# Dividing fifteen expert tiles eight and seven between two stretches of a transformer kernel

### What is the reference?

```python
x = x + _L0_attn_ref(xn, ...) + _L0_ffn_ref(xn, ...)
...
logits = xf @ gate_w + gate_b
top_w, top_i = jax.lax.top_k(logits, K)            # E = 8 experts, K = 2
...
for e in range(E):
    h = gelu(xf @ w1[e] + b1[e])                   # 128 -> 512
    out = out + combine[:, e:e+1] * (h @ w2[e] + b2[e])
shared = gelu(xf @ ws1 + bs1) @ ws2 + bs2
```

### What was edited?

Tiles 0 to 7 have their first products after the global loop, and tiles 8 to 14 after the local loop. The first eight second products stand in the local loop, from step 10 on, and the other seven in the next global loop. Two groups of tiles, in place of one, are transposed in the global loop (steps 33 and 36), the other two in the local loop. The copies that empty the result bank move: group 0 from step 19 to step 15 of the local loop, group 1 to its step 23, groups 2 and 3 in the next global loop to steps 18 and 29. The stores of groups 0 and 1 follow one another.

```diff
-A_..., A_TILES = ..., 34
-A_SECONDS = {2: 4, 4: 5, 6: 6, 8: 7, 13: 8, 15: 9, 17: 10, 19: 11, 23: 12, 25: 13, 27: 14}
+A_..., A_TILES = ..., (33, 36)
+A_SECONDS = {4: 8, 7: 9, 13: 10, 15: 11, 19: 12, 23: 13, 27: 14}
...
-B_SECONDS = {11: 0, 13: 1, 15: 2, 17: 3}
+B_SECONDS = {10: 0, 11: 1, 12: 2, 13: 3, 15: 4, 17: 5, 19: 6, 21: 7}
...
-AB_USES = [("shared", 0, 0, HC), ("hid", 0, 0, 4)]
+AB_USES = [("shared", 0, 0, HC), ("hid", 0, 0, 8)]
...
-BA_USES = [("hid", 0, 4, 2), ("hid", 0, 6, 2), ("tiles", 0, 3, 1), ("hid", 0, 8, NT - 8)]
+BA_USES = [("hid", 0, 8, NT - 8)]
...
 # VectorE, segment_a
-                    if has(m) and i == 11:
-                        y_copy(m, 1)
...
-                    if has(m) and i == 20:
+                    if has(m) and i == 18:
                         y_copy(m, 2)
...
-                    if has(m) and i == 28:
+                    if has(m) and i == 29:
                         y_copy(m, 3)
...
-                    if has(s) and i == 36:
+                    if has(s) and i == 35:
                         tiles_low(s, 0)
+                    if has(s) and i == 38:
+                        tiles_low(s, 1)
...
 # VectorE, segment_b (in a step, the divide and the rope stack stand ahead of these)
-                    if has(s) and i == 19:
-                        y_copy(s, 0)
                     if has(s + 1) and i == 20:
                         count_choices(s + 1)
+                    if has(s) and i == 15:
+                        y_copy(s, 0)
                     if has(s) and i == 21:
-                        tiles_low(s, 1)
+                        tiles_low(s, 2)
                     if has(s) and i == 23:
-                        tiles_low(s, 2)
+                        tiles_low(s, 3)
+                    if has(s) and i == 23:
+                        y_copy(s, 1)
...
-                if has(s):
-                    tiles_low(s, 3)
...
 # TensorE, end of segment_a
-                    hidden(s, 2)
-                    hidden(s, 3)
+                    for n in range(2, 8):
+                        hidden(s, n)
...
 # TensorE, end of segment_b (the attention's products between the tiles stay)
-                    hidden(s, 4)
-                    hidden(s, 5)
+                    hidden(s, 8)
+                    hidden(s, 9)
...
-                    turn_tiles(s, 3)
-                    hidden(s, 8)
-                    hidden(s, 9)
+                    hidden(s, 12)
+                    hidden(s, 13)
```

More of the change, by code:

```diff
@@ L119 @@
 A_RANKS, A_TURN_Y2, A_PROJECT_L, A_TURN_L1, A_LOGITS, A_VALUES = 0, 1, 3, 10, 12, 14
-A_HEADS, A_ROT, A_L_RANKS, A_CWT, A_TILES = (19, 21), (24, 28), 27, 30, 34
-A_SECONDS = {2: 4, 4: 5, 6: 6, 8: 7, 13: 8, 15: 9, 17: 10, 19: 11, 23: 12, 25: 13, 27: 14}
+A_HEADS, A_ROT, A_L_RANKS, A_CWT, A_TILES = (19, 21), (24, 28), 27, 30, (33, 36)
+A_SECONDS = {4: 8, 7: 9, 13: 10, 15: 11, 19: 12, 23: 13, 27: 14}
 B_SCORES, B_TURN_PROBS, B_PV = (0, 2, 4, 6), (3, 5, 7, 9), (6, 8, 10, 12)
@@ L130 @@
           A_ROT[0]: [("rot", -2, 0, 2)], A_ROT[1]: [("rot", -2, 2, 2)], A_L_RANKS: [("l_ranks", -2, 0, 1)], A_CWT: [("cwT", 0, 0, 1)],
-          A_TILES: [("tiles", 0, 0, 1)]}
-AB_USES = [("shared", 0, 0, HC), ("hid", 0, 0, 4)]
+          A_TILES[0]: [("tiles", 0, 0, 1)], A_TILES[1]: [("tiles", 0, 1, 1)]}
+AB_USES = [("shared", 0, 0, HC), ("hid", 0, 0, 8)]
 B_USES = {B_TURN_X: [("xnT", 1, 0, 1)], B_PROJECT_G: [("proj_g", 1, 0, 2)], B_HEADS[0]: [("heads_g", 1, 0, 2)], B_HEADS[1]: [("heads_g", 1, 2, 2)],
-          B_TILES[0]: [("tiles", 0, 1, 1)], B_TILES[1]: [("tiles", 0, 2, 1)]}
+          B_TILES[0]: [("tiles", 0, 2, 1)], B_TILES[1]: [("tiles", 0, 3, 1)]}
 for _name, _steps in (("l_scores", B_SCORES), ("prT", B_TURN_PROBS), ("l_pv", B_PV)):
@@ L519, in _ @@
             for k in range(-1, seqs + 2):
-                if has(k - 1):
-                    store_y(k - 1, 1)
                 if has(k):
@@ L543, in _ @@
                     store_y(k, 0)
+                    store_y(k, 1)
                 if has(k - 2):
@@ L742, in segment_a @@
                         evac.inc(nc.scalar.activation(cwT[:, :], b[0:E + 1, :], ACT.Copy))
-                    if has(s) and i == A_TILES:
+                    if has(s) and i in A_TILES:
+                        g = A_TILES.index(i)
                         act.wait_ge(xn_lo.sem, xn_lo.at(s, 1))
-                        tiles_copy(s, 0)
+                        act.wait_ge(xs_low.sem, xs_low.at(s, g))
+                        tiles_copy(s, g)
                 if has(s):
@@ L749, in segment_a @@
                         gelu_shared(s, c)
-                    for n in GROUPS[0]:
+                    for n in range(8):
                         gelu_tile(s, n)
@@ L768, in segment_b @@
                         if has(s):
-                            act.wait_ge(xs_low.sem, xs_low.at(s, 1))
+                            act.wait_ge(xs_low.sem, xs_low.at(s, 2))
                         xnT_sb.inc(nc.scalar.activation(xnT[:, :], u[:, :], ACT.Copy))
@@ L782, in segment_b @@
                     if has(s) and i in B_TILES:
-                        g = 1 + B_TILES.index(i)
-                        if g == 1:
+                        g = 2 + B_TILES.index(i)
+                        if g == 2:
+                            act.wait_ge(xs_low.sem, xs_low.at(s, g))
                             if has(s + 1):
@@ L811, in segment_b @@
                 if has(s):
[L812 to L815, removed]
                     for n in range(8, NT):
@@ L1646, in segment_a @@
                         turn_weights(s)
-                    if has(s) and i == A_TILES:
-                        turn_tiles(s, 0)
+                    if has(s) and i in A_TILES:
+                        turn_tiles(s, A_TILES.index(i))
                 if has(s):
@@ L1694, in segment_b @@
                     if has(s) and i in B_TILES:
-                        turn_tiles(s, 1 + B_TILES.index(i))
+                        turn_tiles(s, 2 + B_TILES.index(i))
                     if has(l) and i in B_SCORES:
@@ L1711, in segment_b @@
                 if has(s):
-                    hidden(s, 6)
-                    hidden(s, 7)
+                    hidden(s, 10)
+                    hidden(s, 11)
                 if has(m):
@@ L1726, in segment_b @@
                 if has(s):
-                    for n in range(10, NT):
+                    for n in range(14, NT):
                         hidden(s, n)
```

### Where does the old version spend its time?

How to read it: one execution, slowest core, us unless ns; L and a number is a source line. 1 busy time by engine, 2 the same in 40 slices (tenths; PEclk the granted TensorE clock), 3 DMA queues, 4 the chain that set the end, 5 groups by cost and what they waited for, 6 DMA issues and landing times.

```text
span 2112.9 us, 41263 instructions
## 1 busy us (share of the span) xinstructions
PE 1758.9 (83%) x13574; PEld 1132.0 (54%) x13574; DVE 1110.6 (53%) x4381; ACT 1319.6 (62%) x2521; POOL 535.2 (25%) x548
## 2 busy tenths in 40 slices
PE   0779898979889898988889898988989897989653
PEld 0265555646465555646465555646555564647342
DVE  3344556556455556546555565546555655635332
ACT  1647576767767676666767675766767676674420
POOL 0102213122040313123031323214031312330344
PEclk9989999999999999999999999999999999999767
DMA  5101010101011010101001010101101010100212
GB/s 163 34 11 43 22 48 26 49 16 46 19 28 42 26 49 26 45 16 41 28 22 48 26 48 16 55 10 29 41 27 48 26 49 11 45 25 26 84 25 21
DMA packets 119025, 77.18 MB, mean 37 GB/s; under 512 B 18001, under 2 KB 111642, under 8 KB 118810
## 3 DMA queue, kind: packets, MB, share of 16 engines
q1 hardware_dynamic: 103722, 55.58, 9.0%
q0 software_dynamic: 15104, 18.97, 3.4%
HBM read 40.89 MB, written 35.73 MB: 36 GB/s over the span
## 4 chain that ended last, share of the span: by engine, by line
PE 68%; ACT 10%; DVE 9%; issue 9%; POOL 1%; DMA 1%; SPq 1%; POOLq 0%; ACTq 0%; DVEq 0%
PE bank L1471 9%; PE bank L1422 9%; PE bank L1402 9%; PE bank L1455 6%; PE bank L1493 4%; ACT probs L648 4%; PE bank L1451 4%; PE bank L1572 3%; PE bank L1399 3%; PE bank L1585 2%; PE bank L1412 2%; PE bank L1435 2%; PE bank L1507 2%; ACT pr L799 2%; PE bank L1390 1%
## 5 line engine op out<-in xcount | busy, mean ns | idle before, releaser
L648 ACT ACTIVATE probs<-bank,lift 128x512 f32<-128x512 f32 (+2 forms) x1024 | 588.0, 635 | 249.6 <-PE bank L1455 247.7
L563 POOL TENSOR_TENSOR small<-small,consts 128x4 f32<-128x4 f32 x64 | 65.6, 1025 | 1122.0 <-DVE small L1089 652.3
L1422 PE MATMUL bank<-w,hid 128*128 x1920 | 269.5, 285 | 1.5 <-DVE yo L1065 1.5
L1422 PEld LDWEIGHTS bank<-w,hid 128*128 128x128 f32 x1920 | 242.3, 197 | 45.3 <-issue 45.2
L1402 PE MATMUL bank<-xsT_hi,w_parts 128*128 128x128 f16 x1920 | 220.5, 223 | 0.5
L674 ACT ACTIVATE hid<-bank 128x512 f32<-128x512 f32 x240 | 141.7, 597 | 107.8 <-PE bank L1402 107.6
L1402 PEld LDWEIGHTS bank<-xsT_hi,w_parts 128*128 x1920 | 173.3, 97 | 44.1 <-issue 4.1
L1402 PE MATMUL bank<-xsT_lo,w_parts 128*128 128x128 f16 x960 | 193.1, 220 | 0.0
L1471 PE MATMUL bank<-probs,V_g 128*32 128x512 f32 x1280 | 172.4, 611 | 12.5 <-ACT probs L648 12.5
L1451 PE MATMUL bank<-masks,ident 128*128 128x384 f16 (+2 forms) x640 | 171.3, 351 | 6.7 <-ACT probs L648 4.0
L1111 DVE RECIPROCAL rden<-bank 96x16 f32<-96x16 f32 (+2 forms) x160 | 40.2, 251 | 233.8 <-PE bank L1493 233.7
(11 more groups left out here) (248 smaller groups left out, 3361.4 us busy)
## 6 DMA issues: line engine op xcount, KB each, us to landing
xs<-xs_d SPq DMA_DIRECT2D x16, 960.0 KB, 5.1
y_d<-yo SPq DMA_DIRECT2D x48, 256.0 KB
x<-x_dram SPq DMA_DIRECT2D x16, 256.0 KB, 2.8
xn_d<-xn SPq DMA_DIRECT2D x16, 256.0 KB, 2.6
out_dram<-out_sb SPq DMA_DIRECT2D x16, 256.0 KB, 2.7
y_d<-yo SPq DMA_DIRECT2D x16, 192.0 KB
hid<-in_L_ffn_w_dram SPq DMA_DIRECT2D x1, 2048.0 KB
xs_d<-xn,slotn POOLq DMA_INDIRECT x128
```

What stands on the lines that cost most here:

```text
L648: evac.inc(nc.scalar.activation(probs[:, unit % (3 * KVH), 0:n], b[:, 0:n], ACT.Exp, bias=lift[:, 0:1], scale=ATT_SCALE))
L1422: ins = nc.tensor.matmul(ybank[:, k * P:(k + 1) * P], hid[:, hid_slot(n), c * P:(c + 1) * P], w2[:, bass.ds(at[n] * HC + c * P, P)], start ...
```

### What were the times without the change?

| | before |
|---|---|
| median of three runs | 2118.93 us |
| the profiled execution | 2114.7 us, span 2112.9 us |
| TensorE (PE) busy | 1758.9 us, 83% |
| ScalarE (ACT) busy | 1319.6 us, 62% |
| VectorE (DVE) busy | 1110.6 us, 53% |
| GpSimd (POOL) busy | 535.2 us, 25% |
| mean granted TensorE clock | 0.957 of full speed |
| chain that ended last | PE 68%, ACT 10%, DVE 9%, issue 9% |

### Faster or slower?

New time over old: 1.0725, so slower.

The kernel takes 2271.84 us (median of four runs, 2262.14 to 2273.44) against 2117.44 us for the kernel before in the same comparison, a ratio of 1.0725 (95% interval 1.0672 to 1.0777), or 154 us more. The profiled execution has a span of 2260.3 us and a mean granted TensorE clock of 0.91, where it was 0.957.

A forecast was written before the change was run, and what follows sets the result against it. TensorE, running in program order, was taken to bound the period; 4.9 us of new wait less 0.9 and 0.5 us filled gave +3.5 us a period, +48 us over about 14 periods, hence 2165 us, range 2100 to 2195.

The forecast's parts named there:

- TensorE bounds the period and that its idle time decides: Steady period of about 120 us: TensorE bounds it; its idle time in the local loop, about 9.7 us, is what counts.
- the fifth second product would wait about 4.9 us: Local loop, step 15: VectorE's copy ends near 1080.4, TensorE arrives about 1075.5; about 4.9 us of new idle time.
- an older wait: Local loop, step 14: TensorE's 2.60 us wait for a VectorE copy behind the rope chain; about 0.9 us would be filled.
- another 0.5 us would be filled near the loop's end: Near the local loop's end: the moved second products would fill perhaps another 0.5 us of TensorE's idle time.
- 3.5 us of idle time would be added in a period: Whole period: 4.9 us of new wait less 0.9 and 0.5 us filled, a sum of +3.5 us.
- the clock loss after the old gap: After the step 14 wait: a second product takes 1.71 us instead of 1.06; this should stay much as it is.
- The sum of 3.5 us times 14: +3.5 us in each of the 14 or so periods with a rope chain beside them, making +48 us in all.
- the other side's 3.6 us: Step 15 barely waits and four products fill idle time: -3.6 us a period, about 2066 us; faster by over 1%: 0.2.

### Why was the prediction right in direction and wrong in size?

Two causes make the 154 us: of the 119 us by which twelve periods grew, 49 are idle time of TensorE and 70 the same work at a lower clock. The first is a wait that the new order makes: the fifth second product needs the bank that VectorE empties, and VectorE does so only behind the second rope stack. TensorE stands still for 4.95 us in the period read. With nothing but this copy moved ahead of the rope stacks the kernel took 2194.67 us in place of 2271.84. The second cause is TensorE's clock: in that kernel TensorE idled no longer than in the kernel before (156.4 us in twelve periods, against 163.4), but was busy for 64 us longer with the same matmuls. After short waits at the starts of the global loop (1.07, 0.50 and 0.28 us) and of the local loop (1.12 us), all but the one of 0.28 us also in the kernel before, the granted clock now falls to its lower level in most periods; with those waits filled with idle matmuls as well, the kernel took 2119.82 us, ratio 1.0022 (0.9988 to 1.0056) to the kernel before.

- That TensorE bounds the period and that its idle time decides: held as far as it goes. The moved products left the global loop, which became 2.2 us shorter where it kept its clock, and came back in the local loop.
- That the fifth second product would wait about 4.9 us for a copy behind the rope stack: held, with 4.95 us in the trace, in the place foreseen.
- That moved products would fill 0.9 us of an older wait: the wait for the attention's transposed output went from 2.60 to 1.96 us, 0.64 filled. That another 0.5 us would be filled near the loop's end: a wait for ScalarE there went from 1.15 to 0.28 us, 0.87 filled.
- That 3.5 us of idle time would be added in a period: 4.1 us, over twelve periods; this step held. A wait of 1.2 us that was not foreseen stands in the global loop, where the copy of the third group falls behind the other rope stack (step 18) and the next group begins at step 19.
- That "the clock loss after the old gap ... should stay much as it is": this is the step that failed. TensorE's busy time for the same matmuls grew by 5.8 us in a period (1277.63 to 1347.29 us over twelve), more than the idle time did. The forecast put this term at nothing. Around the old gap itself the granted clock fell, from 0.91 to 0.72 over 18 us, and elsewhere the forecast took it as given that all stretches keep the full clock of the one period it had read. Of thirteen global loops in the trace of the kernel before two already start below it, at 0.77 and 0.89 over their first 15 us; in the changed kernel eight of thirteen do.
- The sum of 3.5 us times 14 gave +48 us (49 by its own factors, as the other side's 3.6 us gives about 2069 us and not 2066), where 9.9 us times 12 appear in the twelve periods alone, 119 us. By the idle time alone, 4.1 us times 14 or 57 us, the time would have been about 2176 us, an estimate from the growth of twelve periods that lies inside the forecast's range; the clock, 5.8 us times 14 or 81 us, took it out.

Where the clock went is seen best in the kernel with the copy moved. In two of its global loops TensorE waits the same 1.07 us at the same place; the first 15 us of one run at a granted clock of 1.00 and take in 92 matmuls, those of the other at 0.67 and take in 62, both with 13.14 us busy. The twelve small products of the local projection last 1.42 us in one and 2.60 us in the other. The clock has two levels, 2.4 and 1.2 GHz, and 0.67 is the mean of a stretch that ran about two thirds of the time at the lower. The Trainium skill, "TensorE: Matmul & The Clock Gate", section "Part 1: The HAM clock gate", says that a monitor of the engine's recent activity gates its clock down to half, and that this monitor runs freely and does not start with the kernel. The trace agrees with two levels, as a second product takes 1.06 or 2.07 us; that equal waits have unequal consequences fits a free-running monitor, whose phase no run here shows.

That it is the short waits, and not the dense rows of expert tiles ahead of them, is borne out from both sides, the second of them weakly. The new division with the old order of second products lost 61 us (2176.55 us) with no wait for a copy at all. But filling the short waits took the loss away with the new division unchanged: all thirteen global loops then started at full clock, with the long wait gone and also with it left in. And six added products in each period of the kernel before, some 23 us of work, cost about 50 us (30 to 70). The kernel before, it seems, had its loops fall where the waits mostly did no harm.

Work in place of the 4.95 us wait did not help (2284.82 us): the first 15 us of the global loop still ran at 0.66 to 0.68 in twelve of thirteen periods. And filling the starts with the long wait left in gave 2232.91 us. So the long wait costs 77 to 113 us and the short ones 39 to 75 us, by which is taken away first. The difference is clock: moving the copy took away 51 to 56 us of idle time in twelve periods either way, but 44 us of busy time with the short waits filled and 5.5 us with them unfilled. With them filled and the long wait left, the lower clock stood behind another wait, of 2.16 us for ScalarE in the local loop, in all thirteen periods, and with the long wait gone as well in two. Why the clock falls at one wait and not at another is not shown. Nor was it tried whether the filled kernel keeps its clock when it is shifted in its turn.

And without both losses nothing of a gain is left. With the copy moved and the short waits filled, twelve periods hold 126.8 us of idle time against 163.4 before, and the filled waits alone are 35.6 of that difference (2.97 us in each). Four second products left a loop that was short of time for one that had it, but what they filled, 0.64 and 0.87 us, was mostly taken back by the new wait of 1.2 us in the global loop.

### What carries over to other kernels?

Before a consumer is moved ahead, look at the engine that must free its buffer: in program order, what stands ahead of the freeing instruction is the wait, and here it was read to within 0.1 us from two timelines. Compare the busy time of equal instruction counts before a loss is put down to waits alone; where it grows, look at the granted clock, and in all periods rather than one. Waits of 1 us that cost only their length in one schedule can cost the clock in another, and idle work put into them shows on the chip whether they do.

### What did the runs show that was not expected?

- More matmuls made the kernel faster: thirteen idle products a period, in waits of 2.97 us together, took 75 us off, 2194.67 to 2119.82 us.
- Waits of 1.07, 0.50 and 0.28 us within four microseconds, and a single one of 1.12 us, were followed by half clock in some periods and not in others of the same execution (periods of 120.8 and 128.5 us, with the copy moved).
- The kernel before lost about 50 us (30 to 70) to a shift of 1.4 us in its period, of which some 23 us are the work that made the shift.
